# Two-layer graph network with attention, four batches a core: loads of x ahead of the head weights, weights split in two column halves, a bias row spread by a matmul, new orders

### Which function is being tuned?

```python
h = relu(layernorm(x)); x = x + L0(h, adj)           # x: 32 x 256 x 256, adj: 256 x 256
h = relu(layernorm(x)); x = x + L1(h, adj)

# L0: graph layer
mi, mj = h @ Wi.T, h @ Wj.T
out = deg[:, None] * (mi + b) + adj @ mj             # deg = adj.sum(axis=1)

# L1: attention with 4 heads, then one more head on the joined result, then a feed-forward net
Wh = h @ W_head                                       # 256 x 256 for each head
e  = leaky(f1[:, None] + f2[None, :]); e = where(adj > 0, e, -1e9)   # f1, f2 = Wh @ a[:O], Wh @ a[O:]
hh = elu(softmax(e) @ Wh)                             # joined: 256 x 1024
o  = elu(the same with W_out: 1024 x 256, a_out)
y  = relu(o @ w1 + b1) @ w2 + b2 + o
out = layernorm(y) * gamma + beta
```

### What does the change do?

The load queue now takes the first bias (1 KB, one row) after the adjacency, then the first layer's weights, x of batches 1, 2 and 3, the attention vectors, the four head weights (heads 2 and 3 share a semaphore), the second layer's weights, and the rest as before. The bias row is spread over 128 partitions by a matmul with a row of ones. The split of `wv` goes by column halves (heads 0 and 1, heads 2 and 3), each started by the landing of its own heads, and the eight attention columns are split by themselves, straight from PSUM; the attention columns of the second layer are kept in a tile of their own and split likewise. The features of chunk 0 need the first half only. Bank numbers and the orders of calls on all engines are new, 14 warm-up matmuls stand where there were 32, and some calls go to another engine (for instance `own_scaled(0)` from ScalarE to VectorE, the scaling of the bias from VectorE to ScalarE, several `normalise` from GpSimd to ScalarE and VectorE).

```diff
-            sp.dma_start(x_all[:, 0, 0, :], x[0, 0:P, :]).then_inc(x_loaded[0], 16)
-            sp.dma_start(x_all[:, 0, 1, :], x[0, P:N, :]).then_inc(x0_second, 16)
-            sp.dma_start(adj_i, adj_t.rearrange("(t p) m -> p t m", p=P)).then_inc(adj_in, 16)
-            for f in range(2):
...
+            load_first()
+            load_adjacency()
+            load_first_bias()
+            load_wij(0)
+            load_wij(1)
             load(1)
-            sp.dma_start(a_h[:, :, :, :], a_heads).then_inc(a_heads_in, 16)
-            for h in range(H):
-                sp.dma_start(wv[:, :, NF + h * D:NF + (h + 1) * D],
-                             w_heads[h].rearrange("(t p) o -> p t o", p=P)).then_inc(heads_in[h], 16)
-            sp.dma_start(b_l0[:, :], l0_b.partition_broadcast(P)).then_inc(b_l0_in, 16)
             load(2)
             load(3)
...
+            load_a_heads()
+            load_head(0)
+            load_head(1)
+            load_head(2)
+            load_head(3)
+            load_layer2()
+            load_ffn()

+            def load_first_bias():
+                sp.dma_start(b_row[:, :], l0_b.unsqueeze(0)).then_inc(b_l0_in, 16)

+            def load_head(h):
+                sp.dma_start(wv[:, :, NF + h * D:NF + (h + 1) * D],
+                             w_heads[h].rearrange("(t p) o -> p t o", p=P)).then_inc(heads_in[min(h, H - 2)], 16)

+            def spread_bias():
+                pe.wait_ge(constants, CONST_MEMSETS)
+                pe.wait_ge(b_l0_in, 16)
+                nc.tensor.matmul(bank[:, BANK_BIAS, 0:D], ones_row[:, :], b_row[:, :], start=True, stop=True).then_inc(ad_psum, 1)

             def features(c, b):
-                pe.wait_ge(wv_lo, DT)
+                for j in sorted({h * WV_CHUNKS // H for h in heads_of_chunk(c)}):
+                    pe.wait_ge(wv_lo[j], 1)
+                if c == 0:
+                    pe.wait_ge(columns1_ready, COLUMNS1_LO)
                 pe.wait_ge(h2t_hi, b + 1)

-            def wv_high(f):
-                act.wait_ge(columns1_ready, 1)
-                nc.scalar.activation(wv_s[0][:, f, :], wv[:, f, :], ACT.Copy).then_inc(wv_hi, 1)
+            def wv_high(j):
+                for h in range(j * H // WV_CHUNKS, (j + 1) * H // WV_CHUNKS):
+                    act.wait_ge(*head_landed(h))
+                c = slice(NF + j * H * D // WV_CHUNKS, NF + (j + 1) * H * D // WV_CHUNKS)
+                nc.scalar.activation(wv_s[0][:, :, c], wv[:, :, c], ACT.Copy).then_inc(wv_hi, 1)

-            def wv_low(f):
-                keep_low(wv_s[1][:, f, :], wv[:, f, :], wv_s[0][:, f, :], wv_hi, f + 1, wv_lo)
+            def wv_low(j):
+                c = slice(NF + j * H * D // WV_CHUNKS, NF + (j + 1) * H * D // WV_CHUNKS)
+                keep_low(wv_s[1][:, :, c], wv[:, :, c], wv_s[0][:, :, c], wv_hi, j + 1, wv_lo[j])

-            def keep_head_columns():
+            def head_columns_high():
                 dve.wait_ge(columns_psum, H + 1)
-                nc.vector.tensor_copy(wv[:, :, 0:NF], head_column).then_inc(columns1_ready, 1)
+                nc.vector.tensor_copy(wv_s[0][:, :, 0:NF], head_column).then_inc(columns1_ready, 1)
+
+            def head_columns_low():
+                keep_low(wv_s[1][:, :, 0:NF], head_column, wv_s[0][:, :, 0:NF], columns1_ready, COLUMNS1_HI, columns1_ready)
```

The beginning of TensorE's order:

```diff
-            warm_up(22, 1)
+            warm_up(14, 0)
             turn_adjacency()
-            warm_up(2, 2)
+            turn_h1(0)
+            pe.wait_ge(degrees, 2)
+            spread_bias()
             gathered(0)
-            warm_up(2, 2)
-            turn_h1(0)
-            turn_w(0)
             own_products(0)
-            pe.wait_ge(wt_and_rows_kept, 1)
-            turn_w(1)
-            pe.wait_ge(aht_lo, 1)
-            turn_w(2)
-            turn_h1(1)
-            turn_w(3)
             neighbour_products(0)
-            pe.wait_ge(wt_and_rows_kept, 4)
+            turn_w(0)
+            turn_w(1)
+            turn_h1(1)
             gathered(1)
+            turn_w(2)
+            turn_w(3)
+            pe.wait_ge(deg_b_ready, 2)
             head_rows(0)
-            warm_up(1, 5)
             head_rows(1)
-            warm_up(2, 5)
             head_rows(2)
-            warm_up(1, 5)
             head_rows(3)
```

More of the change, by code:

```diff
@@ L120, in gnn_block_kernel @@
         BANK_AD = 0
[L121 to L136, removed]
+        BANK_BIAS = 0
+        BANK_WT = [2, 4, 7, 1]
+        BANK_COLUMNS = 4
+        BANK_HEADROWS = 0
+        BANK_H1T = [1, 5, 5, 1]
+        BANK_AH = [2, 6, 2, 5]
+        BANK_X1 = [3, 1, 4, 0]
+        BANK_H2T = [3, 0, 5, 6]
+        BANK_L2 = [6, 4, 4, 4]
+        BANK_OT = [0, 1, 3, 4, 5]
+        BANK_FF = [7, 2, 6, 6, 7]
+        BANK_Y = [1, 1, 3, 1, 0]
+        BANK_WH = [[6, 6, 2, 2], [0, 0, 4, 6], [2, 2, 0, 2]]
+        BANK_ROWS = [[4, 4, 0, 0], [5, 1, 1, 6], [1, 1, 0, 2]]
+        BANK_PT = [[3, 5, 1, 6, 0], [1, 4, 6, 1, 0], [5, 1, 7, 2, 0], [2, 5, 1, 1, 0], [7, 0, 0, 7, 1]]
+        BANK_PV = [[3, 0, 6, 6, 0], [4, 6, 0, 7, 0], [5, 4, 0, 7, 0], [4, 7, 6, 3, 0], [7, 0, 0, 0, 2]]
+        HEAD_ORDER = [[0, 2, 1, 3], [1, 0, 2, 3], [0, 3, 1, 2], [1, 0, 2, 3]]
         def tiles(k):
@@ L149, in gnn_block_kernel @@
         x_loaded = [sem(f"x_loaded{b}") for b in range(BATCHES)]
-        heads_in = [sem(f"heads{h}_in") for h in range(H)]
+        heads_in = [sem(f"heads{h}_in") for h in range(H - 1)]
         wij_in = [sem(f"wij{f}_in") for f in range(2)]
@@ L162, in gnn_block_kernel @@
             sem(n) for n in ("wt_psum", "wt_and_rows_kept", "columns_psum", "columns1_ready", "columns2_ready"))
-        WO_CHUNKS = 2
+        WO_CHUNKS, WV_CHUNKS = 2, 2
         wij_hi = sem("wij_hi_done")
-        wv_hi, wv_lo, wo_hi, wo_lo, ffn_hi, ffn_lo = (sem(f"{n}_{part}_done") for n in ("wv", "wo", "ffn") for part in ("hi", "lo"))
-        wij_lo = [sem(f"wij_lo_done{f}") for f in range(2)]
+        wv_hi, wo_hi, ffn_hi, ffn_lo = (sem(n) for n in ("wv_hi_done", "wo_hi_done", "ffn_hi_done", "ffn_lo_done"))
+        wv_lo, wo_lo = [sem(f"wv_lo_done{j}") for j in range(WV_CHUNKS)], [sem(f"wo_lo_done{j}") for j in range(WO_CHUNKS)]
+        COLUMNS1_HI, COLUMNS1_LO = 1, 2
+        COLUMNS2, COLUMNS2_HI, COLUMNS2_LO = KT // 2, KT // 2 + 1, KT // 2 + 2
+        wij_lo = sem("wij_lo_done")
         moments1, moments2, moments3 = (sem(f"moments{i}") for i in (1, 2, 3))
@@ new lines, in load_layer2, with load_ffn @@
+            def load_layer2():
+                sp.dma_start(wo[:, :, :], w_out.rearrange("(t p) o -> p t o", p=P)).then_inc(wo_in, 16)
+                sp.dma_start(a_o[:, :, :].rearrange("p s d -> p (s d)"), a_out.partition_broadcast(P)).then_inc(wo_in, 16)
+            def load_ffn():
+                sp.dma_start(w1_f[:, :, :], w1.rearrange("(t p) o -> p t o", p=P)).then_inc(late_in, 16)
+                sp.dma_start(w2_f[:, :, :], w2.rearrange("(t p) o -> p t o", p=P)).then_inc(late_in, 16)
+                with nc.allow_non_contiguous_dma("one column of biases"):
+                    sp.dma_start(b1_c[:, :], b1.rearrange("(t p) -> p t", p=P)).then_inc(late_in, 16)
+                for row, vec in ((b2_r, b2), (gamma_r, gamma), (beta_r, beta)):
+                    sp.dma_start(row[:, :], vec.partition_broadcast(P)).then_inc(late_in, 16)
@@ L374, in _ @@
             rstd_2(0)
+            rstd_2(1)
+            x_plus_bias(2)
             h1_low(3)
-            x1_plus_beta(0)
[L377 to L382, removed]
-            x1_plus_beta(1)
[L384 to L388, removed]
-            x1_plus_beta(2)
[L390 to L406, removed]
+            normalise(2, 0)
+            x_plus_bias(3)
+            normalise(3, 0)
+            normalise(1, 0)
+            wo_low(1)
+            wo_low(0)
+            rstd_2(2)
+            pt_low(2, 1)
+            rstd_2(3)
+            w1_low()
+            normalise(0, 2)
+            ht_low(2, 1)
+            out_plus_b2(0)
+            w2_low()
+            x1_plus_beta(0)
+            x1_plus_beta(1)
+            ht_low(0, 2)
+            normalise(1, 3)
+            rstd_3(0)
+            normalise(3, 3)
+            x1_plus_beta(2)
             out_plus_b2(1)
@@ L619, in _ @@
-            turn_h1(2)
[L620 to L625, removed]
+            own_products(1)
+            gathered(2)
+            pe.wait_ge(x1_ready, 1)
+            turn_h2(0)
+            turn_columns()
+            neighbour_products(1)
+            turn_h1(2)
+            features(0, 0)
+            pe.wait_ge(x1_ready, 2)
             features(1, 0)
-            features(0, 0)
@@ L661, in _ @@
+            head_out(2, 0)
+            pe.wait_ge(z_ready[0], 2)
+            head_out(1, 0)
+            pe.wait_ge(pt_lo[0], 1)
+            head_out(0, 0)
+            pe.wait_ge(x1_ready, 4)
+            features(1, 1)
             pe.wait_ge(hh_ready[1], 1)
-            turn_h2(2)
             head_out(3, 0)
-            pe.wait_ge(wh_lo[1], 2)
```

(230 more changed lines are left out.)

512 lines of the change are left out of this document (220 added, 292 removed).

### Where does the old version spend its time?

The page is one execution under the profiler, slowest core; times in us unless marked ns, Lnnn a source line. Parts: engine busy times, 40 slices in busy tenths (PEclk is TensorE's granted clock), DMA queues, the critical chain, the costliest instruction groups (busy, mean ns, idle before and its releaser), DMA issues.

```text
span 155.4 us, 3399 instructions; the slowest of 8 cores (152.2 to 155.8 us)
## 1 busy us (share of the span) xinstructions
PE 144.5 (93%) x1066; PEld 130.6 (84%) x1066; DVE 130.5 (84%) x388; ACT 110.6 (71%) x264; POOL 58.1 (37%) x64
## 2 busy tenths in 40 slices
PE   6997999996999998999999999999999999989950
PEld 2366936995999997999999999999999999978830
DVE  1388399999999989999899795799995999669993
ACT  3197528972999999779999869999713877076420
POOL 2145343007687984253327325500530005400531
PEclk9999999999999999999999999999999999999997
DMA  3796897000000000000000000000001000100012
GB/s 91 180 305 117 228 316 123 2 0 0 4 0 0 6 0 0 2 2 4 0 0 0 6 0 0 0 6 0 0 4 68 2 0 4 68 0 0 0 68 70
DMA packets 6849, 6.51 MB, mean 42 GB/s; under 512 B 816, under 2 KB 6704, under 8 KB 6832
## 3 DMA queue, kind: packets, MB, share of 16 engines
q1 hardware_dynamic: 6832, 6.30, 15.2%
HBM read 5.25 MB, written 1.05 MB: 41 GB/s over the span
## 4 chain that ended last, share of the span: by engine, by line
PE 52%; DVE 16%; ACT 10%; DMA 7%; issue 7%; SPq 5%; POOL 1%; POOLq 0%; ACTq 0%; DVEq 0%
PE bank L430 30%; PE bank L569 15%; DMA x_all<-in_x_dram 7%; PE bank L440 6%; DVE p_all L1215 4%; ACT p_all L914 3%; ACT z_all L903 2%; DVE st L1224 2%; PE bank L532 2%; DVE z_all L1329 1%; ACT p_all L946 1%; SPq L231 1%; DVE x_all L1295 1%; DVE wh_lo L1317 1%; SPq L233 1%
## 5 line engine op out<-in xcount | busy, mean ns | idle before, releaser
L345 POOL TENSOR_TENSOR p_all<-p_all,rinv 128x512 f32<-128x512 f32 x14 | 15.6, 1124 | 23.3 <-DVE rinv L1355 23.3
L914 ACT ACTIVATE p_all<-z_all,negm 128x256 f32<-128x256 f32 x40 | 20.0, 511 | 0.2 <-DVE negm L1339 0.2
L903 ACT ACTIVATE z_all<-z_all,f 128x256 f32<-128x256 f32 x40 | 17.5, 507 | 1.9 <-DVE m L1329 1.9
L1329 DVE CUSTOM_DVE_ANT_0 z_all<-bank,mask 128x256 f32<-128x256 f32 x40 | 14.5, 419 | 1.8 <-PE bank L532 1.2
L928 ACT ACTIVATE pt_hi<-bank 128x512 fp32r<-128x512 f32 (+1 forms) x19 | 10.3, 572 | 6.6 <-PE bank L440 6.5
L430 PE MATMUL bank<-pt_hi,wh_hi 128*128 128x256 f32 x64 | 13.5, 292 | 0.0
L569 PE MATMUL bank<-wo_hi,ht_hi 128*128 128x258 f32 x64 | 12.9, 284 | 0.0
L569 PE MATMUL bank<-wo_lo,ht_hi 128*128 128x258 f32 x64 | 12.9, 283 | 0.0
L430 PE MATMUL bank<-wv_hi,h2t_hi 128*128 128x344 f32 x48 | 12.2, 336 | 0.7 <-DVE wh_lo L1317 0.7
L1193 DVE TENSOR_TENSOR pt_lo<-bank,pt_hi 128x512 fp32r<-128x512 f32 (+1 forms) x19 | 12.2, 655 | 0.7 <-ACT pt_hi L928 0.7
L430 PE MATMUL bank<-pt_hi,wh_lo 128*128 128x256 f32 x64 | 12.7, 279 | 0.0
(11 more groups left out here) (159 smaller groups left out, 438.0 us busy)
## 6 DMA issues: line engine op xcount, KB each, us to landing
z_all<-in_L_gnn_W_heads_dram SPq DMA_DIRECT2D x4, 256.0 KB, 7.3
hh_all<-in_L_gnn_W_out_dram SPq DMA_DIRECT2D x1, 1024.0 KB, 12.3
x_all<-in_x_dram SPq DMA_DIRECT2D x3, 256.0 KB, 11.2
out_dram<-x_all SPq DMA_DIRECT2D x3, 256.0 KB, 2.7
wij<-in_L_gnn_W_t_dram SPq DMA_DIRECT2D x2, 256.0 KB, 6.2
y_yg<-in_L_gnn_w_dram SPq DMA_DIRECT2D x2, 256.0 KB, 8.3
x_all<-in_x_dram SPq DMA_DIRECT2D x2, 128.0 KB, 3.2
p_all<-in_adj_t_dram SPq DMA_DIRECT2D x1, 256.0 KB, 4.9
```

The costliest lines, as they stand in the source:

```text
L345: nc.gpsimd.tensor_tensor(p[h], p[h], rinv[h][:, b].broadcast_to([P, NT, N]), ALU.mult).then_inc(pn_ready[h], 1)
L903: nc.scalar.activation(z[h][:, i, :], z[h][:, i, :], ACT.Prelu, bias=f1, alpha=SLOPE).then_inc(leaky_ready[h], 1)
L914: last = nc.scalar.activation(p[h][:, i, :], z[h][:, i, :], ACT.Exp, bias=m, accum_out=rsum[h][:, b, i, :])
L1329: last = nc.vector.tensor_tensor_reduce(z[h][:, i, :], tiles(BANK_ROWS[k][b])[:, h % 2, :], mask[:, i, :], 1.0, -3e38, ALU.add, ALU.max, m ...
```

### How long did it take before?

| | |
|---|---|
| time, median of 3 executions | 156.76 us (156.26 to 158.11) |
| span of the profiled execution, slowest core (core 5) | 155.8 us, of cores 0 to 7: 152.2 to 155.8 us |
| granted TensorE clock, mean of core 5 | 0.989 of full speed |
| TensorE busy | 144.5 us, 93% |
| VectorE busy | 130.5 us, 84% |
| ScalarE busy | 110.6 us, 71% |
| GpSimd busy | 58.1 us, 37% |
| read from and written to device memory | 5.25 MB and 1.05 MB |
| chain that ended last | TensorE 52%, VectorE 16%, ScalarE 10%, loads 7%, issue 7%, load queue's own 5% |

### What was predicted before the run?

TensorE bounds 61.8 to 136.9 us and gains little; the stretch before it, entered through the load of x, can move. 4.8 - 2.1 = 2.7 us plus 0.3 us of waits: 156.8 - 3.0 = 153.8 us, range 150.0 to 158.0.

### Faster or slower?

Run time went down by 0.7%.

The changed kernel takes 155.85 us (median of 15 executions, 154.53 to 156.21 without one of them), the kernel before in the same rounds 157.43 us (155.61 to 158.17). The ratio is 0.993, with a 95% interval of 0.990 to 0.996: a gain of 0.7%, 1.1 us, where 3.0 us were forecast. Executions in which one die ran over 1% longer than the other at a lower clock, or which took over 1.5% more than the fastest of their kernel, count neither in this ratio (so it gives 1.1 us, though the two medians lie 1.6 us apart) nor in any figure that follows.

What follows compares the result with a forecast made beforehand.

Steps and rivals of the forecast that it cites:

- The fewer warm-up matmuls run mostly in idle time and I count nothing for them.: Warm-up matmuls, 30 at 0.46 us before: having fewer was counted as no gain or loss.
- the 0.3 us that the new orders were expected to save: Waits in the middle of the kernel: the new orders may trim them by some 0.3 us.
- There the change gives little back: TensorE's chain from 61.8 to 136.9 us: same products, 317 matmuls in 40 us at 0.126 us each.
- 2.7 us off the arrival at the long TensorE stretch.: Stretch before 61.8 us: earlier x gains 4.8 us, later heads cost 2.1 us, so products arrive 2.7 us sooner.
- The landing of x: Load queue: passing 1.18 MB at 244 GB/s saves 4.8 us; batch 2 lands near 16.5 us, against 21.2 us.
- The later heads: Load queue: the head weights land about 0.5 MB, or 2.1 us, later, charged against the gain from x.
- The rival, 158.9 us.: 25 to 61 us: VectorE and ScalarE set the pace; first features 2.1 us later, nothing regained; slower had chance 0.19.

### Why was the prediction wrong?

The forecast was 153.8 us and a gain of 3.0 us; 155.85 us and 1.1 us were measured. The direction was right, the size was not. Two things that the sum put at nothing cost time: TensorE's clock, some 2.5 us of the slowest core's span, and a longer second part of the kernel, 2.1 us. Against them the first part became shorter by more than was forecast.

**The main cause of the small gain: TensorE's clock.** The change leaves a gap of 1.67 us in TensorE's work behind the transposes of the adjacency. It now has the transposes of the scaled h next, whose input isn't there yet, and the products and the four matmuls of zeros that stood in between are behind it or gone. After the gap the granted clock drops from 1.00 to 0.50 on some cores; on the slowest, core 1, from 9.4 to 16 us, where it ran 25 matmuls in the last 6 us while core 5 ran 52. In 13 of 14 executions the slowest core was one with a mean clock of 0.974 or less. With seven matmuls of zeros put into that gap, and nothing else changed, the kernel took 154.57 us against 155.76 us for the changed kernel beside it, and the slowest span fell from 154.0 to 152.4 us. With six more in the tail, where a second fall sits, it took 154.50 us in rounds where the early fillers alone gave 155.37 us, and 0.983 (0.977 to 0.988) of before; the slowest span was then 151.5 us.

**"The fewer warm-up matmuls run mostly in idle time and I count nothing for them."** This is the step that failed, together with the 0.3 us that the new orders were expected to save. Matmuls of zeros in idle time cost little themselves (0.2 us of span on cores that kept their clock), but the runs with fillers show what they can do there: hold the clock of the products behind them. The forecast took the count from a table of groups, where they look like 9.6 us of work of no use, and did not ask what the idle time would look like under the new order without them. No run put back the removed zeros or the old place of the scaled h alone, so how much of the fall is due to each is not shown.

**"There the change gives little back": the long TensorE stretch.** It gave something away. From the first product with the second layer's weights to the end, with some 692 matmuls in both kernels, the kernel before took 91.8 to 92.1 us on every core and the changed kernel 93.9 to 94.1 us where no late fall came, 95.1 us where one did. With the order of loads alone changed it stayed at 91.9 to 92.3 us, so the 2.1 us belong to the new orders and calls. TensorE now waits in the tail, for instance 0.89 us twice between 131 and 135 us on core 7, where before it was busy for all of 130 to 134 us; the second fall of the clock comes behind these waits. Which of the moved calls makes them was not run.

**"2.7 us off the arrival at the long TensorE stretch."** The sign was right and the size too small. That first second-layer product came at 61.6 us before (median of eight cores) and comes at 56.5 us on the cores that keep their clock, 5 us earlier; from slowest core to slowest core it is 3.7 us earlier. The loads are some 2 us of it: with x of batches 2 and 3 put back behind the head weights, in the kernel with fillers, it comes at 59.0 us instead of 57.1 us on cores that keep their clock, and the time is 157.8 us against 155.4 us. The other 3 us lie in the new orders, the splits and the bias, which were not separated. With both gaps filled the kernel gained 2.4 us in time, near the 3.0 us forecast, but that is luck: the mark came 4.4 us earlier there and the way behind it was 2.0 us longer, where the sum had 2.7 and 0.3 us gained.

**The landing of x.** It was forecast at 16.5 us, from 1.18 MB at 244 GB/s that no longer go ahead. The load that ended VectorE's wait at 21.2 us was that of batch 3, the fourth, and not of the third as the prediction has it. On core 5 that load is now issued at 5.0 us instead of 9.3 us and lands at most 6.7 us later instead of 11.9 us: at 11.7 us or earlier, 4.8 us ahead of the forecast, which counted the bytes and not that the queue issues the load 4.3 us sooner. The statistics of batch 3 begin at 15.5 us, for VectorE has other work until then. And of the 4.6 us that VectorE had waited for x only 0.7 us belonged to the two batches that moved; the 2.3 us for the bias stood right ahead of them.

**The later heads.** They were charged 2.1 us in the sum. With the order of loads changed alone the kernel took 161.84 us, 4.9 us more, through TensorE's order of work and the clock: TensorE waited 5.93 us for head 0 ahead of products that were ready. In the change itself the turning of the weights stands behind the products of batch 0, and no such wait is seen. So 2.1 us is neither the one nor the other; a load that lands later costs what stands behind its first reader in the order.

**The rival, 158.9 us.** It had VectorE and ScalarE pace 25 to 61 us and nothing regained. The arrival 5 us earlier on the cores with their clock intact disproves it.

What stays open: why the clock falls on the cores where work resumes last behind the gap and holds on the others; which calls of the new orders cost the 2.1 us; why the time lies 1.8 us above the slowest span in one kernel's executions and up to 3.1 us in another's; and what the split of the head weights by halves and the spread bias row are worth by themselves, which were not run alone.

### What carries over to other kernels?

Before matmuls of zeros are taken out or work is moved ahead of a wait, look at what TensorE will do in their place: a gap that costs nothing by itself can halve the clock of the products behind it, and with eight cores the one that is hit worst sets the time. Put fillers into the gaps that remain, behind a wait rather than only ahead of all work. When loads change places, look at their first reader in each engine's order, or the earlier load can be bought with a standstill. And when orders are written anew, time the part that was to stay the same: here it took back 2.1 of the 5 us won ahead of it.

### What was not expected of the hardware?

- A wait of 1.67 us, after 0.40 us shortly before, was followed by a fall of the clock to 0.50 on core 1, while core 5 kept 1.00 through the same 1.67 us. The fall came 9 to 11 us into the kernel and lasted 3 to 7 us. In two profiled executions it took the eight cores of 16 on which work resumed last behind the gap (9.08 us and later), and none that resumed at 9.01 us or earlier.
- At 0.50 TensorE is still shown as busy all the time: 6.00 of 6 us with 25 matmuls and with 52.
- In the tail, waits that add up to a little over a microsecond in four (TensorE busy 2.77 of 4 us) were followed by a fall on one core and by none on another with 2.83 us; core 5 of the changed kernel kept its clock with 2.25 of 4 us busy.
